# Metaformer layer on one core: repeating head loads in three DMAs, and the logit scaling of odd steps on ScalarE

## Chip, core and metric

One core of one Trainium2 chip runs the whole kernel. The metric is the device time of one execution in microseconds, the median over the runs. All data is float32.

## What is computed

The input x is an image of 512 x 512 positions with 128 channels. The reference, cut to what matters:

```python
# layer norm over channels, then a triangle product
xn = _ln_c(x)
a = sigmoid((xn @ Wa1 + ba1) * (xn @ Wa2 + ba2))      # 512 x 512 x 16
b = sigmoid((xn @ Wb1 + bb1) * (xn @ Wb2 + bb2))
g = sigmoid(xn @ Wg + bg)                             # 512 x 512 x 128
z = einsum('bikc,bkjc->bijc', a, b)
x = x + g * (_ln(z, ln2_g, ln2_b) @ Wz + bz)
# experts that choose tokens
t = x.reshape(1, 512 * 512, 128)
logits = _ln_t(t) @ gate_w.T + gate_b                 # 64 experts
probs = softmax(logits, axis=tokens)
topv, topi = top_k(probs, 8) for each expert
# pool the 8 tokens, two-layer expert on the pooled row, scatter-add to the 8 tokens
```

## The kernel before

The kernel is written engine by engine; the order of instructions on every engine is the order of its loop body, and semaphores tie the engines together. Work goes in groups: one group is 128 rows i by GT = 8 columns j by 128 channels, so 256 groups (NG), each a 512 KB tile.

**Head.** SyncE issues 14 small loads of weights (L392 to L401), then the first x tiles (L410). ScalarE issues 24 small loads: for each of eight 16-partition strips the same Wz, ln2_g and ln2_b (L642 to L645). VectorE and TensorE wait for all of them (WEIGHT_DMAS, L387) before they fold the weights, L777 to L795; after that VectorE starts the statistics of x at L868.

**Phase 1** normalises each group, projects it to a, b and the gate, and parks the gate and a in DRAM.

**Phase 2** is a loop over the same 256 groups; one step handles one group n, and every engine works at its own lag behind it. A slab is 32 groups (256 columns of one row block); there are eight slabs. For group n:

- TensorE makes h (L1369) from the normalised z, VectorE multiplies it with the gate (L1015 and L1023), GpSimd adds x (L590, which raises y_low, and L592, which raises y_ready).
- VectorE takes eight batch statistics (L1050, helper `stats(t)`) of y. Over a pair of steps it turns them into the inverse root `yroot`, in a chain of twelve small operations (semaphore chain2): eleven of them in the even step, at L818, L820, L822, L823 and so on, between the statistics, and the last, `chain_last`, at L813 in the odd step.
- TensorE transposes y (L1393), ScalarE copies the transposed group from PSUM to the single buffer yT (L736), and TensorE multiplies it with the expert weights (L1408), into banks 4 and 5.
- The logits of group n-3 are scaled by yroot. In even steps ScalarE does it with eight activations (L729), in odd steps VectorE with one operation (L1044).
- TensorE transposes the logits of group n-4 to bank 6 (L1400). VectorE takes their eight largest (MAX8, L1031) and the positions (L1035: MATCH_VALUE_LOAD and FIND_INDEX8), ScalarE negates the largest (L741) and takes the exponential in place with its sum (L745).
- In even steps TensorE also makes one channel of the z product for the next slab (L1356), which VectorE takes at L940 or L936, ScalarE squares (L699) and GpSimd sums (L548, L551). Every fourth step GpSimd normalises a batch of z (L568, L572), TensorE turns it (L1362) and ScalarE moves it (L703). Two pairs of steps at the end of each slab but the last hold the twelve operations `finish` that close the z statistics.

These waits between them tie a step together. ScalarE's copy to yT waits for the transposes and for the logit product of the group before, because yT is one buffer:

```python
act.wait_ge(y_psum, n)
since(act, l_psum, n - 1)
A.activation(yT, psum[:, 2:4, :], ACT.Copy).then_inc(yt_ready, 1)
```

TensorE's transposes of logits wait for the scaled logits, and for the exponential of the group before, because bank 6 is one buffer:

```python
pe.wait_ge(logit_ready, m + 1)
since(pe, exp_done, m)
```

The order of TensorE in one step is: transposes of y (group n-1), transposes of logits (n-4), logit product (n-2), h (n+1), z product in even steps, turn of z in every fourth.

Of the kernel before, what the change touches and what calls it, by code (L numbers as in the profile page):

```python
# [9 lines left out]
ALU = mybir.AluOpType  # L10
ACT = mybir.ActivationFunctionType
AX = mybir.AxisListType

P = 128
CZ = 128
C = 16
E = 64
HID = 512
K = 8
# [12 lines left out]
GT = 8  # L32
HT = GT // 2
U1 = 16
U2 = 8
# [7 lines left out]
CH2 = 12  # L43
# [3 lines left out]
def since(eng, sem, value):  # L47

    if not (isinstance(value, int) and value <= 0):
        eng.wait_ge(sem, value)  # L50


def build(nc, x, Wa1, ba1, Wa2, ba2, Wb1, bb1, Wb2, bb2, ln2_g, ln2_b, Wg, bg, Wz, bz,
# [32 lines left out]
    with ctx:  # L86
# [46 lines left out]
        wz_raw = carve(CZ)  # L133
# [3 lines left out]
        ln2_col = carve(2)  # L137
# [12 lines left out]
        logit = carve(GT, E)  # L150
# [11 lines left out]
        yroot = carve(2, 2 * GT)  # L162
        cand = carve(2, 4, K + 1)
# [163 lines left out]
        def valid(n, end=NG):  # L327

            return not isinstance(n, int) or 0 <= n < end
# [54 lines left out]

            return (q & 1) * 32 + (q >> 1) * 16 + ii

        WEIGHT_DMAS = 5 + 4 + 1 + 2 + 1 + 1 + 3 * GT  # L387

        @block.sync
        def _(sp):  # L390
# [248 lines left out]
        def _(act):  # L639
            A = nc.scalar  # L640

            for j in range(GT):  # L642
                act.dma_start(wz_raw[j * C:(j + 1) * C, :], Wz).then_inc(weights_in, 16)
                act.dma_start(ln2_col[j * C:(j + 1) * C, 0:1], ln2_g.unsqueeze(1)).then_inc(weights_in, 16)
                act.dma_start(ln2_col[j * C:(j + 1) * C, 1:2], ln2_b.unsqueeze(1)).then_inc(weights_in, 16)  # L645
            act.wait_ge(weights_ready, 1)
            act.dma_start(w_z_dram, w_z_made).then_inc(w_z_parked, 16)

# [62 lines left out]
            def body2(r, h, rr):  # L711
                for u in range(U2):
# [20 lines left out]
                    if valid(k):  # L733
                        act.wait_ge(y_psum, n)
                        since(act, l_psum, n - 1)
                        A.activation(yT, psum[:, 2:4, :], ACT.Copy).then_inc(yt_ready, 1)  # L736
                    m, v = n - 4, (u - 4) % U2
                    if valid(m):
                        b, s = v // 4, v % 4
# [32 lines left out]
        def _(dve):  # L772
# [211 lines left out]
            def body2(r, h, rr):  # L984
                for u in range(U2):
# [40 lines left out]
                    if valid(m):  # L1026
# [2 lines left out]
                            since(dve, cand_stored[b], chunk_of(r, u, 4) * 32)  # L1029
                        dve.sem_inc(dve_gate, 1)  # L1030
                        V.max(out=cand[:, b, s, 0:K], in_=psum[:, 6, :]).then_inc(max_done, 1)  # L1031
                    if valid(m):
                        dve.wait_ge(max_done, m + 1)
                        dve.sem_inc(dve_gate, 1)
                        V.max_index(out=place[:, b, s], in_max=cand[:, b, s, 0:K], in_values=psum[:, 6, :]).then_inc(cand_done, 1)  # L1035
                    k, w = n - 3, (u - 3) % U2
                    if u % 2 == 1 and valid(k):
                        dve.wait_ge(l_psum, k + 1)
                        since(dve, lt_psum, k)
                        dve.sem_inc(dve_gate, 1)  # L1040
                        dve.wait_ge(chain2, (r * (U2 // 2) + (u - 3) // 2 + 1) * CH2)
                        dve.sem_inc(dve_gate, 1)
                        root = yroot[:, w // 2 % 2, w % 2 * GT:(w % 2 + 1) * GT]
                        V.tensor_tensor(logit, psum[:, 4 + w % 2, :].rearrange("p (t e) -> p t e", e=E),  # L1044
                                        root.unsqueeze(2).to_broadcast([P, GT, E]), ALU.mult).then_inc(logit_ready, 1)
                    bn = valid(n)

                    def stats(t):
                        if bn:
                            last = V.bn_stats(st2[:, u // 2 % 2, u % 2 * GT + t], yg[:, u % NX, t])  # L1050
                            if t == GT - 1:
                                last.then_inc(ybn_done, 1)

                    if bn:
                        dve.wait_ge(y_low, n + 1)
                    if u == 2:
                        finish(0)
                    if u == 3:
                        finish(6)
                    stats(0)  # L1060
                    chain(2)
                    if u == 2:
                        finish(1)
# [450 lines left out]
```

## Time and profile before

| | |
|---|---|
| median of 3 runs | 2855.85 us (2851.41 to 2858.16) |
| the profiled execution's own time | 2850.01 us |
| its span, first to last instruction | 2848.3 us |
| busy: TensorE, VectorE | 2449.9 us (86%), 2471.4 us (87%) |
| busy: ScalarE, GpSimd | 1572.0 us (55%), 1836.3 us (64%) |
| DMA | 763.53 MB, mean 268 GB/s |
| mean granted TensorE clock | 0.963 |

PE is TensorE, DVE VectorE, ACT ScalarE, POOL GpSimd, SP SyncE; L12 is line 12 of the kernel. Shares of busy time are over the whole span; the stages are the head up to 26 us, phase 1 up to about 1067 us, phase 2 up to about 2725 us, and the tail with the experts. A time in brackets behind a row is idle time of the engine ahead of the instruction, with what ended it.

### The profile page before, as it was taken

To read this page: it belongs to the slowest core of one execution; us is meant where nothing else is said; L and a number is where in the kernel's file an instruction comes from. 1 tells how busy PE (TensorE), PEld (TensorE's weight loads), DVE (VectorE), ACT (ScalarE), POOL (GpSimd) and SP (SyncE) were. 2 spreads that over 40 slices of the span, in tenths; PEclk is the share of its full clock that TensorE was granted. 3 is DMA by queue.
4 is the path that set the end of the run, shared out by engine and by line. 5 is a ranking of instruction groups with operands and counts; after the bars stand their busy time and mean duration, and the time that the engine had idled before them with its cause. 6 is when DMAs were issued, how large, how long until landed. Compare 5 with 4: busy or idle time off the path is not lost. (4 is left out here: it accounts for less than half of the span.)

```text
span 2848.3 us, 74950 instructions
## 1 busy us (share of the span) xinstructions
PE 2449.9 (86%) x16595; PEld 2031.7 (71%) x16595; DVE 2471.4 (87%) x9763; ACT 1572.0 (55%) x4032; POOL 1836.3 (64%) x2714
## 2 busy tenths in 40 slices
PE   5999999999999995898998888889998989988816
PEld 4888888888888883677776676667776767766614
DVE  6999999999999981799999889899998999999941
ACT  3877777777777771354554444455544445545410
POOL 4888888888888782565666555566655656655530
PEclk9999999999999998999999999999999999999957
DMA  5988888888888874788887787778888888889916
GB/s 168 278 283 269 285 279 276 277 270 265 281 278 274 273 251 131 245 295 275 292 289 272 268 276 271 274 268 287 292 271 274 283 269 290 288 301 369 361 34 241
DMA packets 276377, 763.53 MB, mean 268 GB/s; under 512 B 45594, under 2 KB 78812, under 8 KB 275932
## 3 DMA queue, kind: packets, MB, share of 16 engines
q1 hardware_dynamic: 246988, 740.20, 77.2%
q10 hardware_dynamic: 28560, 19.35, 2.3%
q8 instruction: 104, 1.70, 0.2%
q14 instruction: 213, 1.74, 0.2%
q0 software_dynamic: 512, 0.53, 0.1%
HBM read 472.00 MB, written 287.97 MB: 267 GB/s over the span
## 5 line engine op out<-in xcount | busy, mean ns | idle before, releaser
L524 POOL TENSOR_SCALAR arena<-arena 128x128 f32<-128x128 f32 x1792 | 858.3, 493 | 203.1 <-DVE arena L841 203.1
L1327 PE MATMUL psum<-w_all,arena 128*128 128x192 f32 x4096 | 911.3, 328 | 0.1
L590 POOL TENSOR_TENSOR arena<-arena 128x512 f32<-128x512 f32 x256 | 326.3, 1275 | 569.4 <-DVE arena L1015 376.5
L1327 PEld LDWEIGHTS psum<-w_all,arena 128*128 128x128 f32 x4096 | 631.3, 194 | 39.5 <-ACT arena L673 0.4
L1324 PE MATMUL psum<-ident,arena 128*128 128x128 f32 x2048 | 570.0, 279 | 80.2 <-POOL arena L524 47.9
L736 ACT ACTIVATE arena<-psum 128x1024 f32<-128x1024 f32 x256 | 267.1, 1043 | 475.7 <-PE psum L1408 466.2
L1050 DVE BATCH_NORM_STATS2 arena<-arena 128x6 f32<-128x128 f32 x2048 | 502.7, 281 | 7.4 <-POOL arena L590 5.0
L868 DVE BATCH_NORM_STATS2 arena<-arena 128x6 f32<-128x128 f32 x2048 | 506.3, 279 | 0.4 <-issue 0.3
L1408 PE MATMUL psum<-w_exp,arena 128*128 128x64 f32 x4096 | 489.7, 273 | 0.0
L1408 PEld LDWEIGHTS psum<-w_exp,arena 128*128 128x128 f32 x4096 | 482.3, 193 | 0.0
L1369 PE MATMUL psum<-arena 64*128 64x512 f32 x1024 | 299.3, 662 | 142.8 <-DVE arena L1023 140.7
L664 ACT ACTIVATE arena<-psum 128x512 f32<-128x512 f32 x512 | 306.6, 599 | 159.4 <-PE psum L1327 143.8
L1324 PEld LDWEIGHTS psum<-ident,arena 128*128 128x128 f32 x2048 | 288.5, 141 | 134.4 <-POOL arena L524 74.9
L1393 PEld LDWEIGHTS psum<-ident,arena 128*128 128x128 f32 x2048 | 238.5, 145 | 131.6 <-POOL arena L590 39.1
L592 POOL TENSOR_TENSOR arena<-arena 128x512 f32<-128x512 f32 x256 | 324.4, 1267 | 0.0
L1393 PE MATMUL psum<-ident,arena 128*128 128x128 f32 x2048 | 296.5, 284 | 31.7 <-ACT arena L736 16.0
L673 ACT ACTIVATE arena<-psum 128x512 f32<-128x512 f32 x512 | 309.2, 604 | 10.2 <-PE psum L1324 10.2
L1356 PEld LDWEIGHTS psum<-b_flat,arena 128*128 128x128 f32 x1024 | 194.1, 200 | 147.9 <-issue 109.3
L1356 PE MATMUL psum<-b_flat,arena 128*128 (+1 forms) x1024 | 269.1, 409 | 32.5 <-DMA arena<-aT_dram 28.3
L729 ACT ACTIVATE arena<-psum,arena 128x64 f32<-128x64 f32 x1024 | 223.0, 328 | 65.9 <-PE psum L1400 21.9
L745 ACT ACTIVATE psum<-psum,arena 128x512 f32<-128x512 f32 x256 | 169.5, 662 | 131.0 <-DVE arena L1035 121.5
L668 ACT ACTIVATE arena<-psum 128x256 f32<-128x256 f32 x512 | 197.4, 386 | 79.6 <-DVE arena L863 69.3
(187 smaller groups left out, 3250.7 us busy)
## 6 DMA issues: line engine op xcount, KB each, us to landing
arena<-in_x_dram SPq DMA_DIRECT2D x512, 512.0 KB, 5.2
gate_dram<-arena SPq DMA_DIRECT2D x256, 512.0 KB, 5.7
arena<-gate_dram SPq DMA_DIRECT2D x256, 512.0 KB, 5.8
out_dram<-arena SPq DMA_DIRECT2D x256, 512.0 KB, 3.3
arena<-aT_dram SPq DMA_DIRECT2D x128, 256.0 KB, 5.5
aT_dram<-arena SPq DMA_DIRECT2D x64, 256.0 KB, 2.5
b_flat<-in_L_ffn_weight_dram ACTq DMA_DIRECT2D x64, 256.0 KB, 6.3
b_flat<-in_L_ffn_weight_dram SPq DMA_DIRECT2D x32, 512.0 KB, 11.4
```

Source lines behind the costliest of these rows:

```text
L524: norm = G.tensor_scalar(x_in[:, s, t], x_in[:, s, t], norm1[:, par, 0, i + t:i + t + 1], norm1[:, par, 1, i + t:i + t + 1], ALU.mult, ALU ...
L590: G.tensor_tensor(yg[:, s, 0:HT], yg[:, s, 0:HT], xg[:, s, 0:HT], ALU.add).then_inc(y_low, 1)
L592: G.tensor_tensor(yg[:, s, HT:GT], yg[:, s, HT:GT], xg[:, s, HT:GT], ALU.add).then_inc(y_ready, 1)
L664: A.activation(g_out[:, v % 4, half * HT:(half + 1) * HT].rearrange("p (b t) c -> p b t c", b=2), banks[:, :, :, 4 * C:], ACT.Sigmoid).the ...
L673: A.activation(xT1[:, half], psum[:, half, :], ACT.Copy, bias=1.0).then_inc(xt_ready, 1)
L868: last = V.bn_stats(st1[:, u // 2 % 2, u % 2 * GT + t], x_in[:, u % NX1, t])
L1050: last = V.bn_stats(st2[:, u // 2 % 2, u % 2 * GT + t], yg[:, u % NX, t])
L1324: xt = PE.transpose(psum[:, half, t * P:(t + 1) * P], x_in[:, u % NX1, half * HT + t], ident[:, :])
L1327: pr = PE.matmul(psum[:, 2 + 2 * half + t // 2, at:at + 4 * C + CZ], xT1[:, half, t * P:(t + 1) * P], w_all[:, :], start=True, stop=True)
L1356: last = PE.matmul(psum[:, bank, 0:SLAB], at_in[:, slot, k], ba_all[:, k, c, z_cols(slab)], start=(k == 0), stop=(k == KB - 1))
L1393: last = PE.transpose(psum[:, 2 + t // HT, t % HT * P:(t % HT + 1) * P], yg[:, v % NX, t], ident[:, :])
L1408: last = PE.matmul(psum[:, 4 + v % 2, t * E:(t + 1) * E], yT[:, t * P:(t + 1) * P], w_exp[:, :], start=True, stop=True)
```

## The change

There are three edits.

1. The 24 small loads of ScalarE become three, whose source repeats eight times; the count that VectorE and TensorE wait for goes down with them.
2. On VectorE the first statistic of a step, with the wait for y_low ahead of it, is put between MAX8 and the index search.
3. The scaling of the logits in odd steps goes from VectorE to ScalarE, as eight activations like those of even steps. In even steps they stand ahead of the copy to yT; in odd steps they stand behind it, ahead of the negated maximum and the exponential.

```diff
-        WEIGHT_DMAS = 5 + 4 + 1 + 2 + 1 + 1 + 3 * GT
+        WEIGHT_DMAS = 5 + 4 + 1 + 2 + 1 + 1 + 3
...
-            for j in range(GT):
-                act.dma_start(wz_raw[j * C:(j + 1) * C, :], Wz).then_inc(weights_in, 16)
-                act.dma_start(ln2_col[j * C:(j + 1) * C, 0:1], ln2_g.unsqueeze(1)).then_inc(weights_in, 16)
-                act.dma_start(ln2_col[j * C:(j + 1) * C, 1:2], ln2_b.unsqueeze(1)).then_inc(weights_in, 16)
+            act.dma_start(wz_raw, Wz.unsqueeze(0).to_broadcast([GT, C, CZ])).then_inc(weights_in, 16)
+            act.dma_start(ln2_col[:, 0:1], ln2_g.unsqueeze(1).unsqueeze(0).to_broadcast([GT, C, 1])).then_inc(weights_in, 16)
+            act.dma_start(ln2_col[:, 1:2], ln2_b.unsqueeze(1).unsqueeze(0).to_broadcast([GT, C, 1])).then_inc(weights_in, 16)
...
                         A.activation(yT, psum[:, 2:4, :], ACT.Copy).then_inc(yt_ready, 1)
+                    k, w = n - 3, (u - 3) % U2
+                    if u % 2 == 1 and valid(k):
+                        act.wait_ge(l_psum, k + 1)
+                        since(act, lt_psum, k)
+                        act.sem_inc(act_gate, 1)
+                        act.wait_ge(chain2, (r * (U2 // 2) + (u - 3) // 2 + 1) * CH2)
+                        act.sem_inc(act_gate, 1)
+                        for t in range(GT):
+                            at = w % 2 * GT + t
+                            last = A.activation(logit[:, t], psum[:, 4 + w % 2, t * E:(t + 1) * E], ACT.Copy,
+                                                scale=yroot[:, w // 2 % 2, at:at + 1])
+                        last.then_inc(logit_ready, 1)
...
-                    if valid(m):
-                        dve.wait_ge(max_done, m + 1)
-                        dve.sem_inc(dve_gate, 1)
-                        V.max_index(out=place[:, b, s], in_max=cand[:, b, s, 0:K], in_values=psum[:, 6, :]).then_inc(cand_done, 1)
-                    k, w = n - 3, (u - 3) % U2
-                    if u % 2 == 1 and valid(k):
-                        dve.wait_ge(l_psum, k + 1)
-                        since(dve, lt_psum, k)
-                        dve.sem_inc(dve_gate, 1)
-                        dve.wait_ge(chain2, (r * (U2 // 2) + (u - 3) // 2 + 1) * CH2)
-                        dve.sem_inc(dve_gate, 1)
-                        root = yroot[:, w // 2 % 2, w % 2 * GT:(w % 2 + 1) * GT]
-                        V.tensor_tensor(logit, psum[:, 4 + w % 2, :].rearrange("p (t e) -> p t e", e=E),
-                                        root.unsqueeze(2).to_broadcast([P, GT, E]), ALU.mult).then_inc(logit_ready, 1)
...
                     if bn:
                         dve.wait_ge(y_low, n + 1)
+                    stats(0)
+                    if valid(m):
+                        dve.wait_ge(max_done, m + 1)
+                        dve.sem_inc(dve_gate, 1)
+                        V.max_index(out=place[:, b, s], in_max=cand[:, b, s, 0:K], in_values=psum[:, 6, :]).then_inc(cand_done, 1)
                     if u == 2:
                         finish(0)
                     if u == 3:
                         finish(6)
-                    stats(0)
```

ScalarE in phase 2, an odd step before (L736 is the copy to yT, L741 the negated maximum, L745 the exponential; 128x64 activations are the scaling):

```order
L736 ACTIVATE arena<-psum 128x1024 [waits l_psum,y_psum]
L741 ACTIVATE arena<-arena 128x1 [waits max_done]
L745 ACTIVATE psum,arena<-psum,arena 128x512 [waits neg_max,cand_done]
L699 ACTIVATE arena<-b_flat 128x256 [waits z_ready,z_summed]
L703 ACTIVATE arena<-psum 128x512 [waits znt_psum]
```

and the same step in the change, where the copy is L735, the scaling L745, the negated maximum L752 and the exponential L756:

```order
L735 ACTIVATE arena<-psum 128x1024 [waits l_psum,y_psum]
L741 REGISTER_ALU [waits l_psum,lt_psum]
L745 ACTIVATE arena<-psum,arena 128x64 [waits chain2]
L745 ACTIVATE arena<-psum,arena 128x64 x7
L752 ACTIVATE arena<-arena 128x1 [waits max_done]
L756 ACTIVATE psum,arena<-psum,arena 128x512 [waits neg_max,cand_done]
```

Eight activations now stand between the copy and the exponential, and the square and the move of z follow them all.

VectorE in phase 2, an odd step before (two halves of the gate product, the chain's last operation, the maximum, the index search, the scaling, the statistics):

```order
L1015 TENSOR_TENSOR arena<-psum,arena 128x512 [waits h_psum,g_loaded3]
L813 SCALAR_TENSOR_TENSOR arena<-arena 128x16 [waits chain2]
L1023 TENSOR_TENSOR arena<-psum,arena 128x512
L1031 MAX arena<-psum 128x8 [waits lt_psum]
L1035 MAX_INDEX arena<-arena,psum 128x8 [waits max_done]
L1044 TENSOR_TENSOR arena<-psum,arena 128x512 [waits l_psum,lt_psum,chain2]
L1050 BN_STATS arena<-arena 128x6 [waits y_low]
L1050 BN_STATS arena<-arena 128x6 x3
```

and in the change (L1042 is the maximum, L1047 a statistic, L1057 the index search):

```order
L1026 TENSOR_TENSOR arena<-psum,arena 128x512 [waits h_psum,g_loaded3]
L824 SCALAR_TENSOR_TENSOR arena<-arena 128x16 [waits chain2]
L1034 TENSOR_TENSOR arena<-psum,arena 128x512
L1042 MAX arena<-psum 128x8 [waits lt_psum]
L1047 BN_STATS arena<-arena 128x6 [waits y_low]
L1057 MAX_INDEX arena<-arena,psum 128x8 [waits max_done]
L1047 BN_STATS arena<-arena 128x6 x3
```

The scaling is gone, and the wait for y_low now stands ahead of the index search. In even steps the order around the maximum is the same, with the chain's L822 (L833 in the change) behind the index search.

## Rows read from the trace of the kernel before

**Rows 1.** Busy time by stage: us, then PE, PEld, DVE, ACT, POOL, PEclk, DMA
```profile
1700.00:2100.00 400.00, 358.02 (x2413) 283.54 (x2412) 372.97 (x1324) 198.53 (x574) 243.36 (x230) 0.98 0.82 280
```
**Rows 2.** Groups of instructions, 1300 to 2500 us: busy, mean ns, idle before, releaser
```profile
L736 ACT ACTIVATE arena<-psum 128x1024 f32<-128x1024 f32 x195 | 203.6, 1044 | 370.3 <-PE psum L1408 370.3
...
L1044 DVE TENSOR_TENSOR arena<-psum,arena 128x512 f32<-128x512 f32 x97 | 65.2, 672 | 0.0
```
**Rows 3.** Order of time, the head: start us, length us, engine and instruction
```profile
6.57 0.43 SPq L401 DMA_DIRECT2D arena<-in_L_conv_bz_dram  x1
...
7.12 41.76 SPq L410 DMA_DIRECT2D arena<-in_x_dram  x11
...
12.30 0.54 ACTq L645 DMA_DIRECT2D arena<-in_L_conv_ln_b_dram  x1
18.62 0.29 DVE L777 TENSOR_SCALAR arena<-arena 128x128 f32<-128x128 f32 x1 [18.62 <-DMA arena<-in_L_conv_ln_b_dram]
...
25.58 3.19 DVE L868 BATCH_NORM_STATS2 arena<-arena 128x6 f32<-128x128 f32 x16
```
**Rows 4.** DMA issues in the first 30 us: KB each, median us to landing
```profile
arena<-in_x_dram SPq DMA_DIRECT2D x8, 512.0 KB, 7.8
w_z_dram<-arena ACTq DMA_DIRECT2D x1, 256.0 KB, 2.1
```
**Rows 5.** Order of time, VectorE, an odd step (from 2019.16) and an even one (2024.11)
```profile
2020.45 0.69 DVE L1031 MAX8 arena<-psum 128x8 f32<-128x512 f32 x1
2021.29 0.09 DVE L1035 MATCH_VALUE_LOAD arena<-arena,psum 128x8 f32 x1
...
2025.59 0.68 DVE L1031 MAX8 arena<-psum 128x8 f32<-128x512 f32 x1
...
2027.29 0.85 DVE L822 SCALAR_TENSOR_TENSOR arena<-arena 128x16 f32<-128x16 f32 x1
```
**Rows 6.** Order of time, GpSimd, the same even step
```profile
2025.62 1.26 POOL L590 TENSOR_TENSOR arena<-arena 128x512 f32<-128x512 f32 x1
2026.84 1.26 POOL L592 TENSOR_TENSOR arena<-arena 128x512 f32<-128x512 f32 x1
```
**Rows 7.** Order of time, TensorE, over two steps
```profile
2014.32 1.13 PE L1369 MATMUL psum<-arena 64*128 64x512 f32 x4 [0.44 <-DVE arena L1023]
2015.38 1.99 PE L1356 MATMUL psum<-b_flat,arena 128*128 x8
...
2018.08 0.60 PE L1400 MATMUL psum<-ident,arena 128*128 128x128 f32 x4
2018.52 1.90 PE L1408 MATMUL psum<-w_exp,arena 128*128 128x64 f32 x16
...
2023.09 0.41 PE L1400 MATMUL psum<-ident,arena 128*128 128x128 f32 x2
```
**Rows 8.** Order of time, ScalarE, over the same two steps
```profile
2013.49 1.73 ACT L729 ACTIVATE arena<-psum,arena 128x64 f32<-128x64 f32 x8
2015.06 1.07 ACT L736 ACTIVATE arena<-psum 128x1024 f32<-128x1024 f32 x1
...
2016.37 0.66 ACT L745 ACTIVATE psum<-psum,arena 128x512 f32<-128x512 f32 x1
...
2020.52 1.02 ACT L736 ACTIVATE arena<-psum 128x1024 f32<-128x1024 f32 x1 [3.38 <-PE psum L1408]
...
2022.17 0.66 ACT L745 ACTIVATE psum<-psum,arena 128x512 f32<-128x512 f32 x1 [0.53 <-DVE arena L1035]
```
**Rows 9.** Runs of pairs by L1015: us, DVE busy (one per group), PEclk, DMA share, GB/s
```profile
1333.50:1498.80 165.30, 19.10 (x29) 1.00 0.86 291
1527.10:1701.80 174.70, 19.14 (x28) 0.97 0.81 276
...
1166.80:1304.80 138.00, 16.30 (x24) 1.00 0.88 301
2517.40:2686.30 168.90, 20.47 (x30) 0.96 0.99 367
```

## Prediction

> **What bounds the kernel now.** I read the profile by stages first, then who waits for whom inside one step, and last the order of time over a few groups.
>
> In phase 2 VectorE is busy 373.0 of 400 us and TensorE 358.0, ScalarE only 198.5 [rows 1]. So VectorE looks like the bound and ScalarE like the place with room. The groups of instructions say what fills that room: ScalarE's copy of the transposed group (L736) waits 370.3 us in that stretch, and always for TensorE's logit product at L1408 [rows 2]. This idle time is a dependency, so work put behind that copy is not automatically free. I call the copy at L736 C, ScalarE's scaling of the logits (L729) S, the negated maximum (L741) N, the exponential (L745) X; on TensorE the group transposes (L1393) Y, logit transposes (L1400) T, logit products (L1408) L, the h product (L1369) H, the z product (L1356) Z.
>
> Two neighbours hold VectorE itself. At L590 and L592 GpSimd adds x. In an even step the small VectorE operation L822 starts at 2027.29 and takes 0.85 us [rows 5]. It ends at 2028.14, and GpSimd's L592, from 2026.84 for 1.26 us, ends at 2028.10 [rows 6]. So the even step is paced at that point by GpSimd, whose work started in the odd step. The Trainium skill says the same as this row ("GPSIMD Engine Reference", section 1): GpSimd shares its SBUF interfaces with VectorE and contends with instructions that have two SBUF inputs, as L822 has.
>
> At the head VectorE starts its first setup operation at 18.62 us, released by the last of ScalarE's 24 small loads, issued at 12.30 for 0.54 us [rows 3].
>
> **The head.** Three loads take the place of 24, so they are issued by about 2 us. The last load to wait for becomes SyncE's bz, issued at 6.57 [rows 3]. Its landing has no row. From below: the 256 KB w_z store took 2.1 us to land [rows 4], which gives 8.7. From above: ScalarE's last load needed 6.3 us from issue to release with the x loads beside it, which gives 12.9. I take 8.7, since bz is issued before the first x load at 7.12: a gain of 9.9 us, with 5.7 at the other end. The setup takes as long as before (18.62 to 25.58), so the first statistics would stand at 15.7; an x load lands 7.8 us after its issue in the median [rows 3, 4], at 14.9 for the first, so the cover holds narrowly. **Term: -9.9 us.**
>
> **The statistic between MAX8 and the index search.** Now MAX8 at 2020.45 is followed by the index search at 2021.29, 0.84 us later for an operation of 0.69 [rows 5]. A statistic of 0.28 us in the gap would win some 0.2 us. But it waits for y_low, the end of L590. In the even step MAX8 starts at 2025.59 and would free the engine 0.6 us later, at 2026.2, while L590 runs from 2025.62 to 2026.88 [rows 5, 6]. VectorE then stands 0.7 us with the index search queued behind the wait, and behind it L822. That operation could not end before 2028.1 anyway: 2026.9 + 0.2 + 0.1 + 0.6 gives 2027.8. So the loss is covered by the same hold by GpSimd, and the gain too. **Term: 0.**
>
> **The scaling of odd steps leaves VectorE.** L1044 costs 672 ns each [rows 2], 0.59 from start to start, 128 times: 75 us if all of it counted. After it, the odd step is shorter by about 0.5. But the next even step stands at L822 for GpSimd, which has the same four additions to do after the same start. In ordinary pairs of steps this hides the gain completely. It counts only where VectorE itself sets the pace, in the seven odd steps that also close a z slab: 7 x 0.5. **Term: -3.5 us.**
>
> **The scaling on ScalarE.** It is put between C and N. It needs chain_last, which VectorE does 0.6 us into the odd step, long before C ends, so that wait costs nothing. Queued behind it are N and X of group n-4, then the square and the move of znT. X matters most: T of the next step writes bank 6, which X still reads, and waits for it. With S in place a closed ring arises over every pair of steps. Its pieces, from start to start:
>
> - X to T: 2022.17 to 2023.09, 0.92 [rows 7, 8]
> - T to L: 0.44; L to H: 1.90, the length of L's run; H to Z: 1.06; Z to T, with Y between them: 2.70; T to L: 0.44 [rows 7]
> - L to C: 2018.52 to 2020.52, 2.00 [rows 7, 8]
> - C to X, with N but no S between them: 1.31 (2015.06 to 2016.37); S: 1.57 (2013.49 to 2015.06) [rows 8]
>
> That is 12.34 us, and I use 12.3. Before, S was not in it in odd steps: 10.8, below the pace of VectorE and GpSimd, which is why no view shows it. An ordinary run between two slab closings, fourteen pairs, takes 165.3 us: 11.8 a pair [rows 9]. The ring is 0.5 longer. TensorE's own work of a pair is far below both; nothing in the ring overlaps with the rest of the ring.
>
> The sum over phase 2: three runs like that one go from 165.3 to 14 x 12.3 = 172.2, +6.9 each, 20.7. Three runs are like the one of 174.7 us [rows 9]; their surplus of some 9 us is in stalls, which I spread over four pairs that are longer than the ring already, so ten pairs rise by 0.5: +5.0 each, 15.0. The first run, twelve pairs in 138.0 us [rows 9], rises to 147.6: +9.6. Each of the seven runs begins with slack between VectorE and the ring that must be used up first, bounded by 0 and by the 1.6 us that Z's result now waits for VectorE; GpSimd's last z addition waits for the square behind X, which shortens it, so I take 0.8: -5.6. The last slab has no Z, the ring there is 10.5, and its 168.9 us have the DMA engines at 0.99 [rows 9]: no change. **Term: +39.7 us.**
>
> Here the Trainium skill speaks against the change: "ScalarE: Activation LUTs", rules for kernel authors, wants multiplications on VectorE. By its figures in "What ACT_TABLE_LOAD costs" (280 ns + 0.833 ns an element, 93 ns of overlap) I estimate 0.24 us for each of the eight, 1.92 in all, a ring near 12.7 and some 35 us more. The trace has a duration for the same operation, and the trace decides.
>
> **Sum.** -9.9 - 3.5 + 39.7 = +26.3 us. The profiled execution took 2850.0 us with a span of 2848.3; it would become 2876.3. It lies 5.8 below the median of the runs shown, 2855.85, so the forecast for a median is 2882.
>
> **The rivals.**
>
> A, hidden. The ring has more slack than I see (a piece shortens when it is bound, say to 11.9 in all), the freed VectorE time is hidden by GpSimd, and only the head counts: 2855.85 - 9.9 = 2846. For it: all the hidden pieces above, and a ring only 4% above the present pace. Against: the ring's pieces are measured where the next one follows at once, and no two overlap. Chance 0.20. It decides in favour of faster from a ring of about 11.9 downwards.
>
> B, faster outright. GpSimd does not hold VectorE: L822 ends with L592 by accident, and the 0.5 us count in each of some 120 odd steps, with the ring no bound: 2855.85 - 9.9 - 60 = 2786. For it: VectorE is the busiest engine [rows 1]. Against: L822's 0.85 us beside GpSimd's row. Chance 0.04.
>
> C, slower still. The square now follows X 1.6 us later, GpSimd's last z addition waits for it, L590 starts a microsecond later in every second even step, and VectorE, with the statistic and index search behind y_low, can't catch up: 0.4 more on some 85 pairs, 34 us: 2916. For it: in the even step shown L590 starts without idle time before it [rows 6], held by GpSimd's own earlier work. Against: by the ring's pace VectorE has 0.3 to 0.7 us of room a pair. Chance 0.10.
>
> The forecast case has 0.66. Its own range is 2862 to 2899: 0.2 us more or less on the ring is some 17 us, and the head's other end 4.
>
> **How the numbers follow.** Slower by over 0.2% (above 2861.6; 0.2%, 5.7 us, is about what a measurement of this kernel can tell from no change) takes C and most of the forecast case, 0.10 + 0.59 = 0.69. Within 0.2% lies the low edge of the forecast case and a part of A where the ring costs half: 0.12. Faster takes the rest of A, and B: 0.19. The range holds the forecast case and most of A and stops short of B and the far end of C: 2843 to 2905.
>
> **What would show it.** In the profile after: VectorE's first setup operation near 8.7 us and its first statistic near 15.7, every later stage shifted by that; VectorE less busy by about 85 us and ScalarE more by about 225 (128 x 8 x 0.22); the order C, S, N, X in odd steps without idle time between them; T on TensorE released by ScalarE's X, where before it followed Y at once; H no longer waiting for L1023; VectorE waiting for T before MAX8 in even steps or for Z; the runs of fourteen pairs at 172 us. Wrong would be: runs still at 165 (then A), or VectorE's even step starting 0.5 us earlier with L822 short (then B), or GpSimd idle before L551 by over a microsecond with runs near 178 (then C). A first statistic later than 18 us would make the head term wrong.

## The result, and the profile after

The changed kernel takes 3016.45 us (median, 3006.47 to 3024.94); the kernel before, beside it, 2855.55 us. The ratio is 1.056, 95% interval 1.0544 to 1.0583: 161 us slower. The forecast was 2882, at most 2905. The sign was right and the size was missed six times over. The profiled execution of the changed kernel took 3024.59 us with a span of 3022.8; its mean granted clock is 0.914, before it was 0.963.

The page of the changed kernel, busy time by engine (us, share, instructions) and the clock over 40 slices of the span:

```profile
PE 2586.6 (86%) x16595; PEld 2123.2 (70%) x16595; DVE 2403.5 (80%) x9635; ACT 1780.5 (59%) x5056; POOL 1837.4 (61%) x2714
...
PEclk9999999999999979998999998989889998887757
```

VectorE lost 68 us and ScalarE gained 208 us, as the change says. But TensorE, whose instructions are the same 16595, is busy for 137 us more. That is the first sign that its work runs at another clock, not that it does more. The window of phase 2 says it too (columns as in [rows 1]):

```profile
1700.00:2100.00 400.00, 351.08 (x2201) 274.12 (x2200) 324.47 (x1180) 226.66 (x755) 221.06 (x207) 0.91 0.76 255
```

TensorE did 2201 products in 400 us where it did 2413 before, in nearly the same busy time (351 and 358 us); the granted clock is 0.91 instead of 0.98. No engine is busier than 88% of this stretch.

The head, in order of time, answers to [rows 3]:

```profile
2.75 0.60 ACTq L644 DMA_DIRECT2D arena<-in_L_conv_ln_b_dram  x1
...
7.17 0.43 SPq L401 DMA_DIRECT2D arena<-in_L_conv_bz_dram  x1
7.72 3.95 SPq L410 DMA_DIRECT2D arena<-in_x_dram  x8
8.59 0.29 DVE L788 TENSOR_SCALAR arena<-arena 128x128 f32<-128x128 f32 x1 [8.59 <-DMA arena<-in_L_conv_bz_dram]
...
15.55 1.65 DVE L879 BATCH_NORM_STATS2 arena<-arena 128x6 f32<-128x128 f32 x8
```

The setup starts at 8.59 (8.7 was said), the statistics at 15.55 (15.7), and bz is what it waits for.

The groups of instructions in 1300 to 2500 us (busy, mean ns, idle before and its releaser), against [rows 2]:

```profile
L735 ACT ACTIVATE arena<-psum 128x1024 f32<-128x1024 f32 x177 | 182.9, 1034 | 392.1 <-PE psum L1409 391.2
L745 ACT ACTIVATE arena<-psum,arena 128x64 f32<-128x64 f32 x704 | 153.5, 338 | 0.0
...
L1401 PE MATMUL psum<-ident,arena 128*128 128x128 f32 x708 | 110.0, 278 | 124.1 <-ACT psum L756 124.0
```

ScalarE's C still waits 392 us for TensorE, and now TensorE's T waits 124 us for ScalarE's X. Two engines that wait for each other, with none of them full, are the picture of a closed ring. TensorE and then ScalarE over one turn of it, in order of time:

```profile
1907.97 1.13 PE L1370 MATMUL psum<-arena 64*128 64x512 f32 x4 [0.92 <-DVE arena L1034]
...
1910.97 0.63 PE L1401 MATMUL psum<-ident,arena 128*128 128x128 f32 x4 [0.35 <-ACT psum L756]
1911.43 1.90 PE L1409 MATMUL psum<-w_exp,arena 128*128 128x64 f32 x16
1913.26 1.13 PE L1370 MATMUL psum<-arena 64*128 64x512 f32 x4
1914.32 1.99 PE L1357 MATMUL psum<-b_flat,arena 128*128 x8
1916.15 1.04 PE L1394 MATMUL psum<-ident,arena 128*128 128x128 f32 x8
1917.02 0.60 PE L1401 MATMUL psum<-ident,arena 128*128 128x128 f32 x4
1917.46 1.90 PE L1409 MATMUL psum<-w_exp,arena 128*128 128x64 f32 x16
```

```profile
1907.15 1.02 ACT L735 ACTIVATE arena<-psum 128x1024 f32<-128x1024 f32 x1 [2.95 <-PE psum L1409]
1908.07 1.74 ACT L745 ACTIVATE arena<-psum,arena 128x64 f32<-128x64 f32 x8
1909.64 0.26 ACT L752 ACTIVATE arena<-arena 128x1 f32<-128x1 f32 x1
1910.05 0.66 ACT L756 ACTIVATE psum<-psum,arena 128x512 f32<-128x512 f32 x1
...
1919.46 1.03 ACT L735 ACTIVATE arena<-psum 128x1024 f32<-128x1024 f32 x1 [3.27 <-PE psum L1409]
```

C (1907.15), S, N, X (1910.05), T (1910.97), L, H, Z, Y, T, L, and C again at 1919.46: 12.31 us, where the forecast had 12.34. The next rows are what the forecast did not have. TensorE, 100 us earlier, and the clock in one stretch of it:

```profile
1813.43 0.77 PE L1401 MATMUL psum<-ident,arena 128*128 128x128 f32 x4 [1.58 <-ACT psum L756]
1814.00 3.52 PE L1409 MATMUL psum<-w_exp,arena 128*128 128x64 f32 x16
...
1828.96 0.63 PE L1401 MATMUL psum<-ident,arena 128*128 128x128 f32 x4 [1.40 <-ACT psum L756]
1829.43 2.22 PE L1409 MATMUL psum<-w_exp,arena 128*128 128x64 f32 x16
1831.58 2.08 PE L1370 MATMUL psum<-arena 64*128 64x512 f32 x4
1833.59 3.78 PE L1357 MATMUL psum<-b_flat,arena 128*128 x8
```

```profile
1830.90:1837.70 6.80, 6.80 (x19) 4.35 (x19) 3.57 (x19) 2.53 (x8) 1.58 (x2) 0.50 0.86 299
```

Behind a wait of T for X of some 1.5 us the granted clock falls to one half, 1.2 GHz instead of 2.4. There L takes 3.52 instead of 1.90, H 2.08 instead of 1.13, Z 3.78 instead of 1.99. These three are pieces of the ring, so the ring itself becomes longer: from C at 1825.14 to C at 1840.72 it is 15.58. The clock record of the trace has 70 such stretches, 522 us in all; that of before has 29, 214 us.

Two things are told by all the falls together. From 1200 to 2700 us the clock of the changed kernel falls 48 times, and in the 2.2 us ahead of every fall TensorE has waited for over 1.1 us, in 42 of them T for X (1.2 to 2.5 us). In the kernel before it falls 20 times there, 15 of them behind a wait of H for VectorE of 1.1 to 3.0 us. But 98 waits of T for X are as long as that, so most of them bring no fall. And TensorE does not wait much longer in all than before. The waits of the kernel before from 1400 to 2600 us (us in total, times, longest) have

```profile
PE psum L1369 <- DVE arena L1023: 116.8, 168, 2.9
```

and those of the changed kernel 121.7 us of T for X in 87 times, with 22.5 of H for VectorE (both rows stand below). The wait became half as frequent and twice as long, 1.4 us instead of 0.7 on average.

Where the 174.5 us between the two spans lie, by the starts of MAX8 (one per group, 32 groups per slab), in us. "Pairs" is the median pair of steps in the first seven slabs, the 111 pairs parted by whether a stretch at the half clock touches them (their number in brackets); the last column is over the whole trace:

| profiled run | to first MAX8 | slabs 1 to 7 | slab 8 | behind | pairs at full clock | pairs touched | us at half clock |
|---|---|---|---|---|---|---|---|
| before | 1178.5 | 1374.2 | 169.9 | 125.7 | 11.76 (94) | 13.95 (17) | 214 |
| after | 1169.3 | 1519.6 | 205.7 | 128.3 | 12.34 (56) | 15.33 (55) | 522 |
| fill | 1172.7 | 1426.3 | 181.5 | 125.9 | 12.27 (99) | 13.98 (12) | 203 |
| early_scale | 1168.3 | 1384.5 | 178.0 | 127.2 | 11.52 (85) | 12.76 (26) | 282 |
| alternate | 1166.8 | 1368.0 | 175.4 | 125.2 | 11.93 (93) | 13.02 (18) | 241 |

Between the first and the last MAX8 alone the clock is at half for 86 us in before, 385 in after, 69 in fill, 149 in early_scale and 117 in alternate.

### The profile page after: what moved, and what is told of

It reads as the page before. It is cut to its first block and busy times, and to the rows that moved or that the text cites. A ratio compares the mean times of both kernels' runs of the same rounds, so it can differ in the third digit from the quotient of the medians.

```text
span 3022.8 us, 75755 instructions
## 1 busy us (share of the span) xinstructions
PE 2586.6 (86%) x16595; PEld 2123.2 (70%) x16595; DVE 2403.5 (80%) x9635; ACT 1780.5 (59%) x5056; POOL 1837.4 (61%) x2714
## 5 line engine op out<-in xcount | busy, mean ns | idle before, releaser
L590 POOL TENSOR_TENSOR arena<-arena 128x512 f32<-128x512 f32 x256 | 326.6, 1276 | 694.9 <-DVE arena L1026 479.9
L1325 PE MATMUL psum<-ident,arena 128*128 128x128 f32 x2048 | 571.1, 279 | 80.4 <-POOL arena L524 47.2
L735 ACT ACTIVATE arena<-psum 128x1024 f32<-128x1024 f32 x256 | 264.6, 1034 | 578.0 <-PE psum L1409 568.7
L1047 DVE BATCH_NORM_STATS2 arena<-arena 128x6 f32<-128x128 f32 x2048 | 516.3, 282 | 81.0 <-POOL arena L590 79.0
L1409 PE MATMUL psum<-w_exp,arena 128*128 128x64 f32 x4096 | 530.7, 287 | 0.0
L1409 PEld LDWEIGHTS psum<-w_exp,arena 128*128 128x128 f32 x4096 | 521.7, 206 | 0.0
L879 DVE BATCH_NORM_STATS2 arena<-arena 128x6 f32<-128x128 f32 x2048 | 506.6, 279 | 0.4 <-issue 0.3
L1325 PEld LDWEIGHTS psum<-ident,arena 128*128 128x128 f32 x2048 | 289.2, 141 | 134.3 <-POOL arena L524 72.5
L1370 PE MATMUL psum<-arena 64*128 64x512 f32 x1024 | 344.9, 755 | 32.1 <-DVE arena L1034 31.2
L1357 PEld LDWEIGHTS psum<-b_flat,arena 128*128 128x128 f32 x1024 | 220.0, 226 | 182.9 <-issue 141.5
L1357 PE MATMUL psum<-b_flat,arena 128*128 (+1 forms) x1024 | 307.9, 453 | 30.2 <-DMA arena<-aT_dram 24.1
L592 POOL TENSOR_TENSOR arena<-arena 128x512 f32<-128x512 f32 x256 | 324.1, 1266 | 7.7 <-DVE arena L1034 7.7
L1394 PEld LDWEIGHTS psum<-ident,arena 128*128 128x128 f32 x2048 | 246.1, 148 | 115.6 <-issue 51.3
L1401 PE MATMUL psum<-ident,arena 128*128 128x128 f32 x1024 | 166.1, 287 | 177.8 <-ACT psum L756 177.7
L1394 PE MATMUL psum<-ident,arena 128*128 128x128 f32 x2048 | 288.1, 285 | 20.8 <-ACT arena L735 16.1
L1042 DVE MAX8 arena<-psum 128x8 f32<-128x512 f32 x256 | 177.6, 694 | 109.7 <-PE psum L1401 102.5
L1401 PEld LDWEIGHTS psum<-ident,arena 128*128 128x128 f32 x1024 | 119.1, 146 | 205.8 <-issue 169.7
```

The source lines that it names most:

```text
L590: G.tensor_tensor(yg[:, s, 0:HT], yg[:, s, 0:HT], xg[:, s, 0:HT], ALU.add).then_inc(y_low, 1)
L592: G.tensor_tensor(yg[:, s, HT:GT], yg[:, s, HT:GT], xg[:, s, HT:GT], ALU.add).then_inc(y_ready, 1)
L879: last = V.bn_stats(st1[:, u // 2 % 2, u % 2 * GT + t], x_in[:, u % NX1, t])
L1325: xt = PE.transpose(psum[:, half, t * P:(t + 1) * P], x_in[:, u % NX1, half * HT + t], ident[:, :])
L1357: last = PE.matmul(psum[:, bank, 0:SLAB], at_in[:, slot, k], ba_all[:, k, c, z_cols(slab)], start=(k == 0), stop=(k == KB - 1))
L1370: last = PE.matmul(psum[:, half, :], znT[rows, u // ZB % 2, u % ZB], w_z[rows].rearrange("p t c -> p (t c)"), start=True, stop=True)
```

## The experiments

The theory they start from: S between C and X closes the ring, and the ring's waits let TensorE's clock fall, which is the larger part of the loss. The rivals: the loss comes from another part of the change; it is a queue of its own on ScalarE; or the clock only mirrors the waiting and costs nothing itself.

### Which part it is

**scale_only** is the kernel before with the third edit alone.

> The kernel before with the odd steps' scaling moved to ScalarE behind the copy alone, without the head's loads and without the moved statistic. Theory (ring and clock): all of the loss is here, 3015 to 3040 us, 1.056 to 1.065 of before, granted clock 0.91 to 0.92, and pairs of steps of 12.3 us at the full clock and about 15 where the clock is halved. Rival 1 (the statistic with its wait for y_low ahead of the index search makes the loss, alone or together with the scaling): below 2930 us here.

Measured: 3029.22 us, ratio 1.0596 (1.0568 to 1.0625), clock 0.914. The whole loss belongs to the scaling.

**head_only** is the kernel before with the three broadcast loads alone.

> The kernel before with the three repeating loads alone. Theory: the head's gain is passed on whole, 2845 us, 0.9965 of before, first statistics at 15.6 us instead of 25.6. Rival: phase 1 or the end of phase 1 gives it back (a wait on transfers), then the ratio is 0.998 to 1.000.

Measured: 2849.14 us, ratio 0.9972 (0.9958 to 0.9986). The head is worth 8 us, 4 to 12 by the interval; the term was 9.9.

**early_scale** takes the ring away and keeps everything else: ScalarE still scales all logits, ahead of C, in odd steps as in even ones. (Comments behind # in the cuts of code are not in the kernels.)

```
-                    if u % 2 == 0 and valid(k):      # ahead of C
+                    if valid(k):
 ...
-                    if u % 2 == 1 and valid(k):      # behind C
 ...
```

> The change with one edit: in odd steps too, ScalarE scales the logits ahead of the copy to yT, as it does in even steps. Theory (ring and clock): the ring of copy, scaling, exponential and TensorE's two steps loses the 1.6 us of the scaling, which now runs while TensorE still makes the logit product; the ring falls to 10.8 us, below VectorE's and GpSimd's pace of 11.8, the granted clock returns to 0.955 or more, and the time is 2835 to 2850 us, 0.993 to 0.998 of before (the head's 10 us and little else, since GpSimd hides VectorE's gain). Rival 1 (the eight extra activations as such, or the statistic ahead of the index search, cost the time): it stays above 2950 us.

Measured: 2860.1 us, ratio 1.0010 (0.9996 to 1.0024), clock 0.951. With the same work on the same engines, 156 of the 161 us are gone. So it is the place of S, not its work. The upper end of the expectation was 10 us too low. In ordinary pairs nothing is won: by the medians of L1015 and its like the odd step is 4.40 instead of 4.95 us, and the even step is longer by as much (7.73 after 7.13, 7.18 after 6.63). VectorE's freed time is absorbed by GpSimd, as the forecast had it. The held operation, VectorE and then GpSimd in early_scale itself, in order of time:

```profile
1931.26 0.91 DVE L817 TENSOR_TENSOR arena<-arena 128x16 f32<-128x16 f32 x1
```

```profile
1931.07 1.06 POOL L572 TENSOR_TENSOR arena<-arena 128x512 f32<-128x512 f32 x1 [0.18 <-POOL arena L568]
```

and the same in the changed kernel:

```profile
1923.65 0.99 DVE L829 TENSOR_TENSOR arena<-arena 128x16 f32<-128x16 f32 x1
```

```profile
1923.54 1.06 POOL L572 TENSOR_TENSOR arena<-arena 128x512 f32<-128x512 f32 x1 [0.27 <-POOL arena L568]
```

The small operation ends at 1932.17 and 1924.64, GpSimd's at 1932.13 and 1924.60.

That early_scale stands 11 us above head_only and not beside it has another reason. Slab for slab its slabs 2 and 7 are 28.8 us longer than head_only's (415.2 against 386.4), the other five of the first seven 22.2 us shorter (969.3 against 991.5). In slabs 2 and 7 two pairs each take 18.4 to 19.6 us; each of them ends in the first step of a new round of the loop body (u = 0), and there VectorE stands still for nothing that the profile shows ("issue"):

```profile
1382.37 0.69 DVE L1014 TENSOR_TENSOR arena<-psum,arena 128x512 f32<-128x512 f32 x1 [2.32 <-issue]
...
1388.56 0.70 DVE L1030 MAX8 arena<-psum 128x8 f32<-128x512 f32 x1 [4.70 <-issue]
```

The kernel before has such stalls in slabs 3, 4 and 6, shorter ones (pairs of 13.9 to 14.2 us where others have 12.3). I call them stalls at the loop's jump. What decides their place and length was not tested.

**early_nostat** is early_scale with the index search back ahead of all statistics.

> The kernel of early_scale with the index search back ahead of all statistics, so only the head's loads and the scaling ahead of the copy are left. Theory (GpSimd holds the even step's small operation L822 until its second addition L592 ends): the moved statistic neither gains nor loses, because an even step reaches L822 early either way; 2850 to 2862 us, within 0.3% of early_scale. Rival (the index search behind the wait for y_low delays the even step by its 0.7 us of waiting): 2800 to 2825 us.

Measured: 2862.97 us, ratio 1.0020 (1.0003 to 1.0037), beside early_scale's 1.0010. The intervals overlap: the statistic between MAX8 and the index search is worth nothing that can be measured here, as its term said.

### Is it the clock, or does the clock only show the waiting

**fill** is the changed kernel with more work on TensorE, whose results nobody reads: in even steps the last group transpose is done four times more, ahead of T; in odd steps six transposes of the identity stand ahead of H, with a wait for VectorE's z (z_ready), since they use the bank of the z product.

```
-                        for t in range(GT):
+                        for t in (*range(GT), *([GT - 1] * (4 if u % 2 == 0 else 0))):
 ...
+                    taken = z_step(r, h, rr, u - 1) if u % 2 == 1 else None
+                    if taken:
+                        pe.wait_ge(z_ready, taken[0] + 1)
+                        for _ in range(6):
+                            PE.transpose(psum[:, 7, 2 * P:3 * P], ident[:, :], ident[:, :])
```

> The change with added work on TensorE, whose results nobody reads: in even steps four repeats of the last group transpose ahead of the logit transposes that wait for the exponential (0.44 us, in an idle time of 0.35 to 0.54), in odd steps six transposes of the identity ahead of the h product (0.66 us, in an idle time of 0.7 to 0.9). Theory (the ring takes some 40 us, the halved clock the other 120): the engine idles less, the granted clock returns to 0.95 or more, and the time falls to 2880 to 2930 us although there is more work. Rival 2 (the clock is a bystander, the ring's waits make the whole loss): the added work stands in the ring and the time rises to 3020 to 3070 us.

Measured: 2906.34 us, ratio 1.0170 (1.0145 to 1.0196), clock 0.965. More work, and 110 us less. Its row of 400 us:

```profile
1700.00:2100.00 400.00, 378.78 (x2666) 305.30 (x2666) 346.61 (x1261) 244.31 (x814) 238.64 (x222) 0.99 0.80 273
```

The clock is 0.99, and VectorE gets through 1261 operations instead of 1180. So the half clock was a cause of the loss, not a mirror of it.

**fill_y** and **fill_h** have one half of the filling each, the transposes ahead of T and those ahead of H.

> The changed kernel with the four repeats of the last group transpose in even steps alone. Theory (idle of TensorE ahead of the logit transposes makes the granted clock fall): a part of fill's 110 us, 2925 to 2985 us, granted clock 0.93 to 0.95. Rival (the idle ahead of the h product matters alone): no gain here, 3005 to 3030 us.

> The changed kernel with the six identity transposes ahead of the h product in odd steps alone. Theory: a part of fill's 110 us, 2925 to 2985 us. Rival (the idle ahead of the logit transposes matters alone): 3005 to 3035 us.

Measured: fill_y 2911.33 us, ratio 1.0188 (1.0171 to 1.0205), clock 0.965; fill_h 2929.87 us, ratio 1.0259 (1.0229 to 1.0288), clock 0.961. I expected that they would share the gain, and they do not: four short transposes a pair ahead of T win 105 of fill's 110 us, six ahead of H win 87. The four need no wait beside them, so the added wait for z_ready is not what gains. Either filling is nearly enough: little more work of TensorE keeps its clock up here.

**before_fill** is the control: the filling put into the kernel before.

> The kernel before with the same added TensorE work as fill (four repeats of the last group transpose in even steps, six identity transposes ahead of the h product in odd steps). Control for fill. Theory (fill gained because it kept the granted clock up in the ring's idle): before has few low stretches to win back, so the added work can only cost or do nothing: 2855 to 2900 us. Rival (the added work helps by its order or timing, not by the clock): before would gain too, below 2845 us.

Measured: 2865.51 us, ratio 1.0022 (1.0009 to 1.0035). Its row:

```profile
1700.00:2100.00 400.00, 386.53 (x2719) 313.53 (x2719) 370.32 (x1315) 195.62 (x564) 241.37 (x226) 0.98 0.82 278
```

The clock was 0.98 there before and is 0.98 now, and the work costs a few us. So the filling does not win by its order or its timing where the clock was up.

### Does the loss grow with the ring, or set in

**alternate** is the changed kernel with VectorE scaling in every second odd step: the step has S behind C only where u % 4 is 3, and VectorE's multiplication behind the index search where it is 1.

```
-                    if u % 2 == 1 and valid(k):      # ScalarE, behind C
+                    if u % 4 == 3 and valid(k):
 ...
+                    if u % 4 == 1 and valid(k):      # VectorE, behind the index search
 ...
```

> The change, but ScalarE scales behind the copy in every fourth step only (steps 3 and 7 of eight), VectorE scales in steps 1 and 5 as before. Theory (ring, then clock): the ring is 12.3 us in one pair of steps and 10.8 in the next, 11.5 on average, under the present pace of 11.8, so TensorE never idles for long, the granted clock stays at 0.95 or more, and the time is 2845 to 2875 us: not half of the change's loss of 161 us but nearly none. Rival (the loss is a cost of each scaling on ScalarE behind the copy): half of it, 2925 to 2945 us.

Measured: 2843.97 us, ratio 0.9954 (0.9936 to 0.9973), clock 0.958. Half of the edit brings none of the loss: two pairs of 12.3 and 10.8 give a ring of 11.55 on average, below the 11.76 of the kernel before, and the clock stays:

```profile
1700.00:2100.00 400.00, 365.09 (x2397) 285.84 (x2396) 363.54 (x1308) 221.21 (x698) 242.13 (x226) 0.97 0.83 280
```

This is the best of the kernels run. Its interval touches that of head_only (0.9958 to 0.9986), so that it beats the head alone is not shown. In the profiled runs it is 10 us below head_only in slabs 1 to 7, no more than the stalls at the loop's jump move from one kernel to the other.

**alternate_fill** adds the filling.

> The alternate version with fill's added TensorE work. Theory: the ring is below the pace there and the clock already 0.97 in phase 2, so nothing is to be won: 2845 to 2885 us. Rival (the clock still costs there): below 2835 us.

Measured: 2861.72 us, ratio 1.0010 (0.9996 to 1.0025). That is 18 us more than alternate: where the ring is not the bound, the filling is a cost.

### Taking GpSimd's hold away: two misses

I took it as the next bound that GpSimd holds VectorE where its z additions, done in odd steps, push L590 and L592 into the even step. So **before_even** (the kernel before) and **early_even** (early_scale) move the z additions and make_zn to the steps where GpSimd is free, the even ones.

```
-                    for back in (3, 1) if u % ZB == 1 else ():
+                    late = rr != 3
+                    for back in ((4, 2) if late else (3, 1)) if u % ZB == 1 + late else ():
 ...
-                    batch = zn_step(r, h, rr, u) if u % ZB == 3 and valid(n) else None
+                    batch = zn_step(r, h, rr, u - 1) if u % ZB == 0 and valid(n - 1) else None
 ...
```

> The kernel before with GpSimd's side work moved from the odd steps to the step after them: the z additions to steps 2 and 6, the batch of normalised z to steps 4 and 0, behind the two additions of x of that step. Nothing else is changed. Theory (GpSimd's late start in even steps holds VectorE's L822): L590 starts 0.85 us after L1015 in every even step, even steps fall from 7.1 and 6.6 to about 6.2 us, pairs to 11.2, and the time falls by 50 to 80 us to 2775 to 2805 us. Rival (VectorE's own work is the bound, the hold an accident): 2850 to 2860 us.

> The kernel of early_scale with GpSimd's side work moved as in before_even. Theory: with the hold gone, the 0.55 us an odd step that VectorE got rid of count at last: pairs of 10.7 us, a time of 2700 to 2750 us, some 50 below before_even. Rival (TensorE's own work of a pair, about 10.6 us, with its waits, or the transfers become the bound at once): no faster than before_even minus the head's 7 us.

Measured: before_even 2952.65 us, ratio 1.0328 (1.0301 to 1.0355); early_even 2904.02 us, ratio 1.0153 (1.0124 to 1.0183). Both were expected well below 2855 and are above it, 150 to 200 us off. VectorE and then GpSimd in an even step of before_even, in order of time:

```profile
1711.86 0.54 DVE L824 SCALAR_TENSOR_TENSOR arena<-arena 128x16 f32<-128x16 f32 x1
1712.32 0.28 DVE L1051 BATCH_NORM_STATS2 arena<-arena 128x6 f32<-128x128 f32 x1
1712.54 0.54 DVE L801 TENSOR_SCALAR arena<-arena 128x16 int32<-128x16 int32 x1
1712.99 0.28 DVE L1051 BATCH_NORM_STATS2 arena<-arena 128x6 f32<-128x128 f32 x1
1713.41 0.69 DVE L803 TENSOR_SCALAR arena<-arena 128x16 int32<-128x16 int32 x1
1714.01 0.28 DVE L1051 BATCH_NORM_STATS2 arena<-arena 128x6 f32<-128x128 f32 x1
1714.24 0.54 DVE L805 TENSOR_TENSOR arena<-arena 128x16 f32<-128x16 f32 x1
...
1714.93 0.17 DVE L807 TENSOR_TENSOR arena<-arena 128x16 f32<-128x16 f32 x1
```

```profile
1711.64 0.73 POOL L548 TENSOR_TENSOR arena<-arena,b_flat 128x256 f32<-128x256 f32 x1
1712.32 0.73 POOL L551 TENSOR_TENSOR arena<-arena 128x256 f32<-128x256 f32 x1
1713.34 0.73 POOL L548 TENSOR_TENSOR arena<-arena,b_flat 128x256 f32<-128x256 f32 x1 [0.29 <-POOL arena L551]
1714.02 0.73 POOL L551 TENSOR_TENSOR arena<-arena 128x256 f32<-128x256 f32 x1
```

An operation of the chain takes 0.17 us when GpSimd is still (L807), and 0.54 or 0.69 beside it: L803 ends at 1714.10, GpSimd's L548 at 1714.07; L805 at 1714.78, L551 at 1714.75. Each small operation is held until the GpSimd instruction under way has ended, while the statistics between them (0.28) are not held. The even step has the chain, the odd one only statistics and the chain's last operation. So GpSimd's work in odd steps is in the better place, and I had moved it onto what it holds: by medians the even steps of before_even take 8.08 and 7.90 us where I had said 6.2 and before has 7.13 and 6.63. The clock was down there too (0.937, in early_even 0.945), but the pairs that no stretch at the half clock touches are enough for the loss: 12.86 us on average against 11.97, 100 us in 112 pairs, where slabs 1 to 7 are 94 us longer. The Trainium skill ("GPSIMD Engine Reference", section 1) names two kinds of VectorE instructions that contend with GpSimd, those with two SBUF inputs and those in a 2-port performance mode. L805 and L824 agree, with two inputs; L801 and L803 have one input and are held as well, and no run here shows in which mode they ran.

early_even is 49 us below before_even. Some 7 of them are the head's. Here the 0.55 us of each odd step count: odd steps take 4.40 instead of 4.95 us, and the even ones, 8.07 and 7.89, are no longer than in before_even. Stalls in slabs 2 and 7 take a part of it back (209.5 and 220.9 us, 208.1 and 205.3 in before_even).

## Why the prediction was wrong

**The head, -9.9: right.** Both marks came within 0.15 us, the first MAX8 9.2 us earlier; alone it measured 7 to 8 us.

**The statistic, 0: right**, by early_nostat beside early_scale.

**The scaling leaves VectorE, -3.5: right in kind.** In ordinary pairs GpSimd's hold absorbs it; early_scale shows it with the ring away. The size of the term can't be read from its time, which the stalls at the loop's jump move by more than that.

**The ring of 12.3 us: right.** It is 12.31 in the rows, 12.34 in the median of the pairs at full clock. That such pairs follow one another is what the sum over the ring took for granted.

**The sum over the ring, +39.7: here the prediction failed,** by an omission above all. The sum took every piece at the length that it has at the full clock. The ring gathers TensorE's slack into a wait of T for X, 1.4 us on average and about one in each pair (121.7 us in 87 waits, below), the clock falls behind such waits, and the ring's pieces on TensorE grow with it. Between fill and the changed kernel lie 93.3 us in slabs 1 to 7, 8 to 18 in each of them, and 24.2 in slab 8; by the runs' medians it is 110 of the 161. As before_fill shows no gain of the filling by itself and 7 us of cost in slabs 1 to 7 (1381.3 against 1374.2), I take 110 as what the clock costs at least. The sentence that set TensorE aside was wrong as well: its own work is not far below the ring, for 358.0 of 400 us [rows 1] is 10.6 us of a pair of 11.8.

The size of the term at the full clock is less sure. With the clock at before's level (fill), slabs 1 to 7 are 52.2 us longer than before (1426.3 - 1374.2) where 39.7 were said. But slabs 2 and 7, which get the long stalls at the loop's jump as in early_scale, hold 38.3 of them, and the other five some 14. In slabs 1 and 5, which have no stalls in either kernel, it is 7.4 and 5.1, where the term's pieces give about 8.8 (9.6 - 0.8) and 6.1 (6.9 - 0.8). So the ring's own price was about right, and what the term lacked at the full clock is the stalls that came to slabs 2 and 7. Slab 8, "no change", is 11.6 longer there (181.5 - 169.9); without S in the ring it has 178.0 in early_scale and 175.0 in head_only, so at most 3 to 7 of the 11.6 are the ring's.

The pairs agree. In the changed kernel half of all pairs are touched by the half clock, 14.71 us on average against 12.47 for the others: 55 x 2.24 = 123 us. In the kernel before 17 are touched, 13.97 against 11.97: 34 us. The difference, 89 us, is close to the 93.3 that fill leaves out in the same slabs, although some of the touched pairs are long by a stall too.

**The rivals.** A had the price of a hidden ring, and alternate is the kernel in which it holds. B is refuted by early_scale. C named a further loss and a wrong place for it: its 34 us were to come over GpSimd and y_low, with GpSimd late. In the windows GpSimd is busy for 221 of 400 us, less than before, and of the waits of the changed kernel from 1400 to 2600 us (us in total, times, longest) TensorE's for ScalarE and VectorE's for TensorE are the large new ones:

```profile
PE psum L1401 <- ACT psum L756: 121.7, 87, 2.5
...
DVE b_flat L951 <- PE psum L1357: 84.9, 43, 4.0
DVE arena L1047 <- POOL arena L590: 58.6, 137, 1.3
...
DVE arena L1042 <- PE psum L1401: 45.1, 52, 1.6
...
PE psum L1370 <- DVE arena L1034: 22.5, 18, 4.9
POOL arena L551 <- ACT arena L698: 21.6, 33, 1.1
```

The last row is the wait that C named, GpSimd's z addition for the square. It is there, but with 20.8 us in fill as well, so it does not make the difference between the two.

**What stays open.** How the clock is decided was not measured; the runs say only where it fell and what held it. The stalls at the loop's jump make slabs 2 and 7 some 10 to 14 us longer than their neighbours in fill and early_scale and not in the kernel before; the rows show their place, but no run here tells why they are long in one kernel and short in the other.

## What to carry to other kernels

Work moved onto an idle engine is judged by the ring it closes: add the pieces from a buffer's reader back to its next writer, and compare with the pace. A ring only a few per cent above the pace need not cost only a few per cent: if TensorE is in it, its slack can gather into one wait in each turn, its granted clock may fall, and the pieces grow that made the ring. Here it helped to put such work ahead of the link that others wait for, or to do it in every second step. Before moving anything onto GpSimd look at which VectorE operations run beside it.

## What the runs showed of the hardware

- The granted clock fell to 1.2 GHz although TensorE was busy for 351 of 400 us and T never waited longer than 2.5 us for X. The Trainium skill ("TensorE: Matmul & The Clock Gate", section "Why this matters for your kernels") warns of long idle gaps between bursts; here short waits that come back, one of 1.4 us on average in nearly every pair, were enough, and one of 1.2 to 2.5 us stood ahead of 42 of 48 falls. Four transposes that nobody reads, once in a pair of 12.3 us (T's four take 0.44 us), held the clock and won 105 us.
- A VectorE operation of 0.17 us on 128x16 takes 0.54 to 0.99 us beside a GpSimd one in the rows shown and ends within 0.04 us of its end, one with a single tensor input too; statistics beside it keep their 0.28 us.
- Eight scalings by ScalarE, 128x64 each with a scale per row, take 1.57 us from the first's start to the next instruction's, 0.2 us each.
